# Routing of the last expert stage, computed block by block

## The edit

The routing becomes a class of its own (`GroupedRoute`), cut into 23 pieces that each work on one block's 256 columns. Block 0's pieces run ahead of the experts. The pieces of block i + 1 run inside block i, piece p behind the second product of step p + 2. TensorE turns the next block's weights at step 26, ScalarE stores them at step 27, and SP writes them to memory ahead of the load for step 31. The work tiles W and L move to the region of the transposed tokens, T1 and T2 shrink to 256 columns. With `parts` set, all four blocks are straight code. The core of the diff:

```diff
     def blocks(self, eng, block):
+        if self.parts:
+            for i in range(NB):
+                block(i, i, 0, self.passes[0], self.passes[0])
+            return
...
 def experts_tensor(pe, e, r, extra=None):
             if first and c == 1:
-                route_turn(pe, k, r)
+                if e.parts:
+                    r.turn(pe, 0)
+                else:
+                    route_turn(pe, k, r)
+            if e.parts and i + 1 < NB and c == r.TURNED:
+                r.turn(pe, i + 1)
             if c >= e.lag:
-                if c == e.lag and first:
+                if c == e.lag and first and not e.parts:
                     pe.wait_ge(r.wt_ready, NB)
...
 def experts_scalar(act, e, r):
             if isinstance(j, int) and j == 0 and c == 1:
-                route_store(act, e.k, r)
+                if e.parts:
+                    r.store(act, 0)
+                else:
+                    route_store(act, e.k, r)
+            if e.parts and i + 1 < NB and c == r.STORED:
+                r.store(act, i + 1)
...
-def experts_vector(dve, e, count=True):
+def experts_vector(dve, e, count=True, late=None):
                               ALU.mult).then_inc(e.weighted, 1)
+            if late:
+                late(i, c)
             if c == e.lag + 2 and known(j, 1):
-                add_sum(j, (NB - 1) if isinstance(i, int) else i - 1)
+                add_sum(j, i - 1 if known(i, 1) else NB - 1)
...
 def experts_sync(sp, e, r, between=None):
-    for q in range(NB):
-        sp.wait_ge(r.wt_ready, q + 1)
-        sp.dma_start(r.kept[:, bass.ts(q, BLK)], r.WT[:, bass.ts(q, BLK)]).then_inc(r.kept_ready[q], 16)
+    if e.parts:
+        r.keep(sp, 0)
+    else:
...
     for at, (g, i, c, n) in enumerate(e.spread_steps()):
+        if e.parts and i + 1 < NB and c == r.KEPT:
+            r.keep(sp, i + 1)
...
+class GroupedRoute(Route):
+    PIECES = 23
+    STARTS, TURNED, STORED, KEPT = 2, 26, 27, 31
+    BANK = (4, 5, 4, 5)
+    def vector(self, dve, own, q, piece):
+        nt, t0, t1 = TPB, TPB * q, TPB * (q + 1)
+        L, W, T1, T2 = r.L[:, t0 * E3:t1 * E3], r.W[:, t0 * E3:t1 * E3], r.T1, r.T2
...
+        if piece == 0:
+            dve.wait_ge(r.exped, 1)
+            own.settle(dve.tensor_tensor(tokens(L), tokens(W), over(k.row("gate_bias"), 1, nt), ALU.add))
+        elif piece == 1:
+            own.mark(dve.tensor_tensor(best[0], *halves(L), ALU.max))
+            own.settle(dve.tensor_tensor(second[0], *halves(L), ALU.min))
+        elif piece in (2, 4):
+            m = piece // 2
+            own.mark(dve.tensor_tensor(best[m], *halves(best[m - 1]), ALU.max))
+            own.settle(dve.tensor_tensor(worse[m], *halves(best[m - 1]), ALU.min))
+            if m == 2:
+                own.settle(dve.tensor_tensor(second[m], *halves(second[m - 1]), ALU.max))
+                own.settle(dve.tensor_tensor(second[m], second[m], worse[m], ALU.max))
+        elif piece == 3:
+            own.settle(dve.tensor_tensor(second[1], *halves(second[0]), ALU.max))
+            own.settle(dve.tensor_tensor(second[1], second[1], worse[1], ALU.max))
+        elif piece == 5:
+            own.settle(dve.tensor_tensor(total, best[2], second[2], ALU.add))
+            own.settle(dve.tensor_tensor(four(T1), over(pg(total), 2, G3), over(pg(total), 3, G3), ALU.is_gt))
+        elif piece == 6:
+            own.settle(dve.tensor_tensor(four(T2), over(pg(total), 2, G3), over(pg(total), 3, G3), ALU.is_equal))
+        elif piece == 7:
+            own.settle(dve.tensor_tensor(tokens(T2), tokens(T2), over(k.before[:], 1, nt), ALU.mult))
+        elif piece == 8:
+            own.settle(dve.tensor_tensor(T1, T1, T2, ALU.add))
+        elif piece == 9:
+            own.settle(dve.tensor_reduce(rank, groups(T1), AX.X, ALU.add))
+        elif piece == 10:
+            own.settle(dve.tensor_scalar(low, rank, TG - 0.5, FAR, ALU.is_gt, ALU.mult))
+            own.settle(dve.tensor_tensor(groups(T1), groups(L), over(low, 2, GE), ALU.add))
+        elif 11 <= piece < 14:
+            for t in range((piece - 11) * nt // 3, (piece - 10) * nt // 3):
+                own.mark(dve.max(r.top[:, t0 + t, :], tokens(T1)[:, t, :]))
+            own.wait()
+        elif 14 <= piece < 18:
+            for t in range((piece - 14) * nt // 4, (piece - 13) * nt // 4):
+                own.mark(dve.match_replace(tokens(T2)[:, t, :], r.top[:, t0 + t, :], tokens(T1)[:, t, :], -3.0e38))
+            own.wait()
+        elif piece == 18:
+            own.settle(dve.tensor_tensor(T1, T1, T2, ALU.not_equal))
+        elif piece == 19:
+            own.settle(dve.tensor_tensor(W, W, T1, ALU.mult))
+        elif piece == 20:
+            own.settle(dve.tensor_reduce(z, tokens(W), AX.X, ALU.add))
+        elif piece == 21:
+            own.settle(dve.tensor_scalar(z, z, 1e-20, None, ALU.add))
+            own.settle(dve.reciprocal(rz, z))
+            own.settle(dve.tensor_scalar(rz, rz, 2.5, None, ALU.mult))
+        elif piece == 22:
+            dve.tensor_tensor(tokens(W), tokens(W), over(rz, 2, E3), ALU.mult).then_inc(r.w_ready, 1)
+    def turn(self, pe, q):
+        pe.wait_ge(self.w_ready, q + 1)
+        if q >= 2:
+            pe.wait_ge(self.wt_ready, q - 1)
+        for t in range(TPB):
+            mm = pe.transpose(self.k.PS[0:E3, self.BANK[q], bass.ts(t, P)],
+                              self.W[:, bass.ts(TPB * q + t, E3)], self.k.identf[:])
+        mm.then_inc(self.w_turned, 1)
+    def store(self, act, q):
+        act.wait_ge(self.w_turned, q + 1)
+        act.activation(self.WT[:, bass.ts(q, BLK)], self.k.PS[0:E3, self.BANK[q], :],
+                       ACT.Copy).then_inc(self.wt_ready, 1)
+    def keep(self, sp, q):
+        sp.wait_ge(self.wt_ready, q + 1)
+        sp.dma_start(self.kept[:, bass.ts(q, BLK)], self.WT[:, bass.ts(q, BLK)]).then_inc(self.kept_ready[q], 16)
...
 def grouped_experts(k):
-            route_grouped(dve, k, r, own)
-            experts_vector(dve, ex, count=False)
+            for piece in range(r.PIECES):
+                r.vector(dve, own, 0, piece)
+            def late(i, c):
+                if i + 1 < NB and r.STARTS <= c < r.STARTS + r.PIECES:
+                    r.vector(dve, own, i + 1, c - r.STARTS)
+            experts_vector(dve, ex, count=False, late=late)
```

More of the change, by code:

```diff
@@ L712, with __init__ @@
     GATE, UP, ACC, TURN = 0, 2, 6, 7
-    def __init__(self, k, name, passes, func, nm, ring, later=None):
-        self.k, self.passes, self.func = k, passes, func
+    def __init__(self, k, name, passes, func, nm, ring, later=None, parts=False):
+        self.k, self.passes, self.func, self.parts = k, passes, func, parts
         self.nm, self.XH, self.XL, self.later = nm, nm.XH, nm.XL, later
@@ L950, in experts_sync @@
     k = e.k
-    for q in range(NB):
-        sp.wait_ge(r.wt_ready, q + 1)
-        sp.dma_start(r.kept[:, bass.ts(q, BLK)], r.WT[:, bass.ts(q, BLK)]).then_inc(r.kept_ready[q], 16)
+    if e.parts:
+        r.keep(sp, 0)
+    else:
+        for q in range(NB):
+            sp.wait_ge(r.wt_ready, q + 1)
+            sp.dma_start(r.kept[:, bass.ts(q, BLK)], r.WT[:, bass.ts(q, BLK)]).then_inc(r.kept_ready[q], 16)
     for at, (g, i, c, n) in enumerate(e.spread_steps()):
+        if e.parts and i + 1 < NB and c == r.KEPT:
+            r.keep(sp, i + 1)
         if g == 0 and n == 0:
@@ L1980, in _ @@
             output(NT - 1)
[L1983 to L2036, removed]
@@ new lines, with __init__, halves @@
+class GroupedRoute(Route):
+    PIECES = 23
+    STARTS, TURNED, STORED, KEPT = 2, 26, 27, 31
+    BANK = (4, 5, 4, 5)
+    def __init__(self, k, name):
+        super().__init__(k, name, E2, 2)
+        self.W, self.L = k.XT[:, 0:NT * E3], k.XT[:, NT * E3:2 * NT * E3]
+        self.T1, self.T2 = k.RB[:, 9344:9600], k.RB[:, 9600:9856]
+        self.top = k.RB[:, 5888:6016].rearrange("p (t j) -> p t j", j=8)
+        self.small = k.RB[:, 8320:8320 + 8 * NT * G3].rearrange("p (n g) -> p n g", n=8)
+    def vector(self, dve, own, q, piece):
+        k, r = self.k, self
+        nt, t0, t1 = TPB, TPB * q, TPB * (q + 1)
+        L, W, T1, T2 = r.L[:, t0 * E3:t1 * E3], r.W[:, t0 * E3:t1 * E3], r.T1, r.T2
+        tokens = lambda a: a.rearrange("p (t e) -> p t e", e=E3)
+        groups = lambda a: a.rearrange("p (g e) -> p g e", e=GE)
+        four = lambda a: a.rearrange("p (t g h) -> p t g h", g=G3, h=G3)
+        pg = lambda a: a.rearrange("p (t g) -> p t g", g=G3)
+        small = lambda n: r.small[:, n, t0 * G3:t1 * G3]
+        total, rank, low = small(0), small(1), small(2)
+        z, rz = r.z[:, t0:t1], r.rz[:, t0:t1]
+        n = nt * G3
+        def halves(a):
+            pairs = a.rearrange("p (m two) -> p m two", two=2)
+            return pairs[:, :, 0], pairs[:, :, 1]
+        best = [T1[:, 0:4 * n], T2[:, 0:2 * n], small(3)]
+        second = [T1[:, 4 * n:8 * n], T2[:, 2 * n:4 * n], small(4)]
+        worse = [None, T2[:, 4 * n:6 * n], small(5)]
+        if piece == 0:
```

(7 more changed lines are left out.)

## The program it belongs to

```
scores = sigmoid(x @ gate_w.T)                    # 64 experts
sc = scores + gate_bias                           # 8 groups of 8 experts
group_scores = sum of the two largest sc of each group
keep the 4 best groups; among their experts the 8 best by sc
tw = scores of those 8, divided by their sum + 1e-20, times 2.5
for each expert: y += w_dense[:, e] * (silu(x @ We_gate) * (x @ We_up)) @ We_down
y += silu(x @ Ws_gate) * (x @ Ws_up) @ Ws_down    # shared expert
```

## The kernel as it stood

| what | us |
|---|---|
| median of 3 runs | 1520.96 |
| the profiled execution, its own time | 1521.66 |
| its span, first to last instruction | 1520.0 |
| TensorE matmul busy in the span | 1325.3 (87%) |
| VectorE busy in the span | 1054.7 (69%) |
| ScalarE busy in the span | 920.6 (61%) |
| POOL busy in the span | 879.8 (58%) |

### One profiled run, no edit

One profiled execution on the slowest core, in us unless ns is written; L12 is line 12 of the kernel. 1 busy time (PEld: TensorE's weight loads), 2 busy tenths in 40 slices (PEclk: granted clock), 3 DMA queues, 4 the chain that ended last, 5 costly groups with the idle time before them and its releaser, 6 DMA issues. The chain is left out here.

```text
span 1520.0 us, 23959 instructions
## 1 busy us (share of the span) xinstructions
PE 1325.3 (87%) x7572; PEld 1004.3 (66%) x7572; DVE 1054.7 (69%) x2133; ACT 920.6 (61%) x1391; POOL 879.8 (58%) x619
## 2 busy tenths in 40 slices
PE   8789999797788888779669999998898359999998
PEld 8767777465365666746558887884466348787786
DVE  6534444497699999879756666675576866666665
ACT  4468788553687887467436665555665237555554
POOL 4168888400799999732037775663255038666665
PEclk9689999898899999899679999999999679999999
DMA  6021110000000000040044335443000134443442
GB/s 253 1 58 48 43 43 33 2 2 1 1 1 1 1 0 0 1 168 2 2 108 128 128 125 177 129 125 150 1 1 14 42 91 131 121 130 123 126 124 84
DMA packets 51557, 103.25 MB, mean 68 GB/s; under 512 B 6248, under 2 KB 10928, under 8 KB 49936
## 3 DMA queue, kind: packets, MB, share of 16 engines
q1 hardware_dynamic: 51472, 102.17, 21.8%
HBM read 99.99 MB, written 2.16 MB: 67 GB/s over the span
## 5 line engine op out<-in xcount | busy, mean ns | idle before, releaser
L1541 POOL TENSOR_TENSOR RA<-RW 128x1024 f32<-128x1024 f32 x128 | 246.7, 1968 | 85.9 <-ACT RW L1502 85.9
L881 ACT ACTIVATE PS<-PS 128x512 f32<-128x512 f32 (+1 forms) x260 | 151.1, 582 | 216.3 <-PE PS L677 215.7
L974 POOL TENSOR_TENSOR l3f_hid_rest<-RW,l3f_hid_high 128x512 fp32r<-128x512 f32 x132 | 170.9, 1295 | 142.4 <-ACT l3f_hid_high L873 142.4
L974 POOL TENSOR_TENSOR l2f_hid_rest<-RW,l2f_hid_high 128x512 fp32r<-128x512 f32 x128 | 165.7, 1295 | 136.8 <-ACT l2f_hid_high L873 136.8
L974 POOL TENSOR_TENSOR l0f_hid_rest<-RW,l0f_hid_high 128x512 fp32r<-128x512 f32 x128 | 165.5, 1294 | 64.1 <-ACT l0f_hid_high L873 55.6
L934 DVE TENSOR_TENSOR RW<-RW,PS 128x512 f32<-128x512 f32 (+1 forms) x260 | 178.6, 687 | 11.7 <-DVE RW L929 0.9
L1572 PE MATMUL PS<-identf,RA 128*128 128x128 f32 x1024 | 139.9, 287 | 36.9 <-DVE RA L1463 32.7
L1572 PEld LDWEIGHTS PS<-identf,RA 128*128 128x128 f32 x1024 | 118.1, 147 | 72.6 <-DVE RA L1463 69.4
L1463 DVE SCALAR_TENSOR_TENSOR RA<-RA,RW,PS 128x1024 f32<-128x1024 f32 x128 | 156.9, 1276 | 10.9 <-ACT PS L1508 10.9
L1508 ACT ACTIVATE PS<-RA 128x1024 f32<-128x1024 f32 x128 | 130.1, 1026 | 54.3 <-DVE RA L1463 51.5
L934 DVE TENSOR_TENSOR RW<-RD,PS 128x512 f32<-128x512 f32 x128 | 87.9, 687 | 108.2 <-ACT PS L881 100.0
(11 more groups left out here) (347 smaller groups left out, 3279.6 us busy)
## 6 DMA issues: line engine op xcount, KB each, us to landing
RD<-l2f_kept SPq DMA_DIRECT2D x128, 256.0 KB, 3.6
RB<-l3f_kept SPq DMA_DIRECT2D x128, 256.0 KB, 3.7
RD<-l0f_kept SPq DMA_DIRECT2D x32, 256.0 KB, 3.1
RA<-in_w SPq DMA_DIRECT2D x2, 2048.0 KB, 9.7
RA<-in_wg SPq DMA_DIRECT2D x2, 1024.0 KB, 9.6
RA<-in_wu SPq DMA_DIRECT2D x2, 1024.0 KB, 11.5
RA<-in_wd SPq DMA_DIRECT2D x2, 1024.0 KB, 13.4
RC<-in_wg SPq DMA_DIRECT2D x1, 2048.0 KB, 8.0
```

The costliest lines, as they stand in the source:

```text
L881: act.activation(gate, gate, e.func, bias=st.bias).then_inc(e.acted, 1)
L974: pool.tensor_tensor(rest, hid, high, ALU.subtract).then_inc(e.hidden_ready, 1)
L1541: pool.tensor_tensor(*pair_scores(r, h), ALU.add).then_inc(added, 1)
```

## Measured

Run time went down by 0.72%.

The changed kernel takes 1513.41 us (median of 4 runs, 1510.69 to 1515.78) beside 1520.47 of the old one in the same comparison; the ratio is 0.9928, 95% interval 0.9901 to 0.9955. It is faster by more than 0.2%, and the time is the forecast's. The sum behind it isn't: in the profiled execution the last stage, from the sigmoid's start to the end of the span, is 10.55 us shorter (1202.22 to 1520.0 before, 1205.67 to 1512.9 after), where I had 7.6, and the stages ahead of it, whose code is the same, ended 3.45 us later. What follows goes by the last stage.

A forecast was written before the change was run, and what follows sets the result against it. The prediction saw 24.34 us of VectorE routing with nothing beside it, then TensorE as the bound; -13.7 + 1.3 + 0.4 + 4.4 = -7.6 gave 1514.1 profiled, 1513.4 as median, range 1508 to 1518.

The forecast's parts named there:

- Head: Routing ahead of block 0: cutting it to 256 columns shortens 24.34 us to 10.6, saving 13.7 (12.6 to 14.2).
- Handover: After block 0's routing, one table write and its landing before the first load: gain between 0 and 3.05, taken as 0.
- Slow restart: TensorE's slow start in block 0 after idling: expected unchanged, taken as 0, at most 2.0 us if gone.
- Turns in the blocks: Four TensorE transposes in each of blocks 0 to 2: 0.44 us a time, 1.3 lost.
- Port in block 0: VectorE pieces wait for POOL's three operations in a row at four places, 1.1 us each: 4.4 lost (0 to 8.8).
- the 23: Operations per block with both inputs in SBUF, taking turns with POOL: 20 tensor-tensor and, by assumption, three tensor-scalar.
- Port in blocks 1 and 2: VectorE pieces at steps 5 to 8 wait for POOL: 0.2 us per block, 0.4 lost (0 to 2.6).
- Straight code: Blocks 1 to 3 without a loop: its return costs nothing, taken as 0 (0 to 2 x 0.90 gained).

The follow-up runs named there:

- the kernel without pieces: Changed kernel with the 22 first routing pieces of blocks 1 to 3 left out, one small operation standing for piece 22; 1508.29 us, last stage 304.18.
- straight code alone: Old kernel with only blocks 1 to 3 written as straight code, routing still whole ahead of them; 1521.64 us, last stage 317.4.
- the second comparison: Changed kernel run again without edit beside the old kernel; 1514.56 us against 1525.22, ratio 0.9926.

## Looking back

### Why the prediction was right, and where it was not

- **Head, -13.7.** Measured: 24.34 to 10.53, -13.8. (The upper end of what is saved is 14.1 by its own sum, not 14.2.)
- **Handover, 0.** The step failed. From the routing's end to the first product it was 8.95 (1227.62 to 1236.57), it is 8.10 (1217.25 to 1225.35): -0.85. I took the load of 4.12 as the nearest row for the write and so the upper end of 3.05; the write, of half the size, is 2.27 from issue to landing. The Trainium skill's 2.0 us for the fixed part (DMA: Bandwidth & Descriptors, Anatomy of one DMA) was nearer than my row, though the page fits it to DMAs that GpSimd issues and this one is SyncE's.

```profile
1236.57 0.70 DVE RW L929
```

- **Slow restart, taken as unchanged.** It cost 0.3 more. TensorE starts block 0 at the lower level of its clock (1.2 GHz), its matmuls 0.43 apart instead of 0.23; over the first 5 us the granted clock is 0.65 before and 0.59 after, and the 40th matmul starts 10.61 and 10.91 into the block. Before, TensorE came from sixteen transposes (3.62) and a wait of 6.75; after, from four (1.06) and a wait of 8.46. Without pieces the 40th starts at 11.06.

```profile
1238.04:1243.04 5.00, 5.00 (x15) 4.00 (x16) 3.00 (x5) 3.27 (x7) 3.77 (x3) 0.65 0.75 163
...
1226.82:1231.82 5.00, 5.00 (x14) 3.94 (x15) 3.08 (x5) 3.00 (x6) 3.77 (x3) 0.59 0.79 158
```

- **Turns in the blocks, +1.3.** Blocks 1 and 2 grew by 0.37 and 0.42, and by 0.45 and 0.48 against straight code alone (69.39 each); 0.44 each fits.
- **Port in block 0, +4.4.** The mechanism was right, the size was not: 3.0 by the kernel without pieces. I had four meetings at 1.1. There were two: piece 5 (1.59) and piece 21 (0.65). Counted by matmul starts against the kernel without pieces, they cost 1.9 and 0.9, more than the idle time shows, because a matmul shown as 0.39 overlaps the next and the first after a stop holds the second for 0.34 instead of 0.23; another 0.3 is lost from piece 2 on, and that kernel's later clock takes 0.15 off. Piece 2 waited once (1.32), most of it within the slack, and piece 10 waited once for about 0.3 (0.49, 0.18 in the head). That the tensor-scalar operations belong to the 23, which no row decided, is shown by the 0.97 and 1.16. The Trainium skill counts `tensor_scalar` in where it works in a two-port mode (SBUF — State Buffer, Who interferes with whom). The trace agrees that it waits; which mode it ran in no row shows.

```profile
1235.66 1.32 DVE L2054 TENSOR_TENSOR RB<-RB 128x64 f32<-128x64 f32 x1
...
1253.85 0.49 DVE L2073 TENSOR_SCALAR RB<-RB 128x32 f32<-128x32 f32 x1
```

- **Port in blocks 1 and 2, +0.4.** Nothing: the kernel without pieces has the same block 1 (69.86 and 69.84).
- **Straight code, 0.** The boundary wait went from 0.90 to 0.81 at three boundaries, 0.3.
- **The end, no term.** Block 3 and what follows it are 0.51 shorter, and 0.46 of it are the last four transposes, which took 1.12 before (granted clock 0.50, 1.2 GHz) and 0.66 after (1.00, 2.4 GHz). Straight code alone kept 1.11. In both kernels TensorE had waited 0.5 to 0.7 three times just before; why the clock fell in one alone stays open.

```profile
1515.39 1.12 PE L813 MATMUL PS<-identf,RW 128*128 128x128 f32 x4 [0.69 <-ACT RW L867]
...
1508.82 0.66 PE L817 MATMUL PS<-identf,RW 128*128 128x128 f32 x4 [0.69 <-ACT RW L876]
```

The terms measured are -13.8 - 0.85 + 3.84 (block 0: pieces, turn and restart) + 0.37 + 0.42 - 0.51 (block 3 and the end), -10.5 in all. That the total met the median to 0.01 was luck: the sum was 3 us too cautious in the last stage, and the stages ahead were 3.45 us longer in the profiled execution; in the second comparison the kernels lay 10.7 us apart. With -10.5 the forecast would have been 1510.4, still inside its range. The direction, and the cost that speaks against the change, were found for the right reason.

### What to carry to other kernels

Before work is slid under a bound engine, look not only whether its engine has time, but what its operands share with a neighbour: VectorE operations with two SBUF inputs took turns with POOL, whole operations at a time (0.42 alone, 1.45 beside POOL's 1.30), and a pair of them waited twice. Put such pairs where POOL has one operation per step, and POOL's bursts beside operations with one input or into a gap where VectorE waits anyway; that gave back all of the 3 us here. And when a total agrees, add up the stages before believing the terms.

### What the runs showed of the hardware that was not expected

A tensor-scalar operation of four columns waits for POOL like a wide one: 0.17 us alone, 0.97 and 1.16 beside POOL. The stages ahead of the last, with the same code, ended anywhere from 1201.21 to 1208.62 us over nine profiled executions, the later ones with the lower granted clock (0.90 against 0.92 to 0.94 from 300 to 450 us), so that a change of a few microseconds in one stage is read more sharply from that stage's own stretch than from the whole time.
